# A decoder layer with a 128-step recurrence: residuals by TensorE, side work placed anew, and the first chunk split by feature halves

### What does this kernel compute?

```python
# x: (32, 128, 256); LN = layer norm over 256 features
x = x + RWKV(LN(x))                  # k, v, r projections, WKV scan, W_output
# cross attention, a recurrence over the 128 tokens, q = LN(x), k = v = ctx
r        = decay * r + ctx_t * ctx_t
retained = q_t * r
inp      = retained @ Wi.T + bi
gate     = sigmoid(inp @ Wg.T + bg)
blended  = gate * state + (1.0 - gate) * inp
state    = tanh(blended @ A.T + inp @ Bm.T)
x        = x + state @ Wo.T + bo
# feed-forward with quantised activations and ternary weights, inner size 1024
scale = 127.0 / clip(max(abs(h), axis=-1), 1e-05)          # activations
wscale = 1.0 / clip(mean(abs(w)), 1e-05)                    # weights
x = x + bitlinear(silu(bitlinear(LN(x), w_gate)) * bitlinear(LN(x), w_up), w_down)
```

### Which lines change?

- The first chunk's residual x is added by TensorE: x times the identity starts the sum of the attention output in PSUM, and statistics, norm and bias add read it there. The same is done for the last chunk's second residual; its bias-added x goes into PSUM at step 112, and `copy_state` copies the sum out later.
- The maximum of the centred x no longer goes through `scale_max`; the constants are folded elsewhere.
- In the first chunk transposition, retention product, `inp`, `gate` and `ginp` are done in two feature halves, each in its own bank.
- The second chunk's first norm goes from GpSimd to ScalarE; `mix_weights_now(1)`, `square_ctx(SECOND)`, `recurrence_weights` and several side pieces change places. In the third chunk's feed-forward (`late`), the second half's transposition, both evacuations, the down projection and the last residual are moved behind the last step. Numbers of warming matmuls change.

```diff
-SUM_AT = [1, 2, 4, 6, 7, 8, 9, 10, 11, 12, 13]
+SUM_AT = [0, 1, 2, 7, 8, 9, 10, 11, 12, 13, 14]
-CLIP_AT = [..., 31, 32, 34, 38, 43, 47, ...]
+CLIP_AT = [..., 31, 32, 38, 39, 44, 47, ...]
-TERNARY_AT = [..., 37, 38, 41, 44, 50, ...]
+TERNARY_AT = [..., 37, 39, 41, 45, 50, ...]
-FILL_AHEAD = [1, 2, 1, 2]
+FILL_AHEAD = [1, 2, 4, 2] + [1, 2, 1, 2] * 3
...
+            def residual_x(s):
+                wait(pe, s_kvr[0], s.c + 1)
+                pe.matmul(ps_x[0:s.n, 0:D], ident[0:s.n, 0:s.n], xin[0:s.n, s.c, :], start=True, stop=False)
+            def residual_state(s):
+                wait(pe, s_x2bo, s.c + 1)
+                wait(pe, s_xqT, s.c)
+                pe.matmul(ps_f[0:s.n, 0:D], ident[0:s.n, 0:s.n], x2bo[0:s.n, s.c], start=True, stop=False)
...
+            def kept_bank(h):
+                return (ps_x, ps_f)[h][:, 0:FIRST.n]
+            def inp_bank(m):
+                return (ps_x, ps_gu[1])[m][:, 0:FIRST.n]
+            def gate_bank(m):
+                return (ps_f, ps_gu[0])[m][:, 0:FIRST.n]
+            def from_half(bank, w, src, k, done):
+                for m in range(H):
+                    last = pe.matmul(bank(m), w[:, k, m * P:(m + 1) * P], src[FIRST.p][:, k, 0:FIRST.n], start=(k == 0),
+                                     stop=(k == H - 1))
+                    if k == H - 1:
+                        last.then_inc(done, 1)
+            def inp_from(k):
+                pe.wait_ge(s_ret, k + 1)
+                from_half(inp_bank, wi, ret, k, pe_inp)
+            def gate_from(k):
+                pe.wait_ge(s_inp, k + 1)
+                from_half(gate_bank, wg, inp, k, pe_gate)
+            def retained_half(h):
+                dve.wait_ge(pe_xn2T, h + 1)
+                dve.tensor_tensor(tokens(ret[s.p], s)[:, h], kept_bank(h).rearrange("p (t b) -> p t b", b=B),
+                                  rseg[s.set][:, h, :, 1:s.seg].rearrange("p b t -> p t b"), ALU.mult).then_inc(s_ret, 1)
+            def norm1_second():
+                act.wait_ge(s_nmean, 1)
+                act.activation(x_second[0:n], xin[0:n, SECOND.c, :], ACT.Identity, bias=nmean[p][0:n, 0:1])
+                act.wait_ge(s_norm[0], norm_at(SECOND, "root"))
+                act.activation(xn1[p][0:n], x_second[0:n], ACT.Copy, scale=rs[0][p][0:n, 0:1]).then_inc(s_xn[0], 1)
...
 # ScalarE
-                (scaled_first, 2, 1), (mix_weights_now, 0), (evac_k, FIRST), (mix_weights_now, 1),
+                (scaled_first, 2, 1), (mix_weights_now, 0), (evac_k, FIRST), (norm1_second,),
-                (evac_k, SECOND), (evac_inp, FIRST), (evac_gate, FIRST),
+                (evac_k, SECOND), (mix_weights_now, 1), (evac_inp_half, 0), (evac_inp_half, 1), (square_ctx, SECOND), (evac_gate_half, 0), (evac_gate_half, 1),
-             late: (20, silu_tanh, 3), (28, quantise_h, 0), (29, evac_hq, 0), (30, evac_hq, 1),
+             late: (20, silu_tanh, 3), (28, quantise_h, 0),
+             end: (evac_hq, CHUNKS[-2], 0), (evac_hq, CHUNKS[-2], 1), (take_silu_table,), ...
 # VectorE
-                (quotient, dve, FIRST), (retention, FIRST), (residual1, FIRST),
-                (stats2, FIRST), (norm2, dve, FIRST), (retained, FIRST), (recurrence_weights, 0),
-                (recurrence_weights, 1), (recurrence_weights, 2), (recurrence_weights, 3), (gated_inp, dve, FIRST),
+                (quotient, dve, FIRST), (retention, FIRST), (recurrence_weights, 0), (stats2, FIRST),
+                (first_residual_bias,), (norm2, dve, FIRST), (retained_half, 0), (retained_half, 1),
+                (recurrence_weights, 1), (recurrence_weights, 2), (gated_half, 0), (gated_half, 1),
+                (recurrence_weights, 3),
-             late: (28, quantise_h, 1), (31, residual3),
+             late: (28, quantise_h, 1),
-             end: (residual2, LAST), (stats3, LAST), (centre3, dve, LAST), (absmax3, LAST), (scale_max, LAST), (invert_max, LAST),
-                (scale_x, LAST), (quantise_x, LAST), (clamped_max, LAST), (hidden_last, LAST, 0),
+             end: (stats3, LAST), (centre3, dve, LAST), (absmax3, LAST), (invert_max, LAST),
+                (scale_x, LAST), (quantise_x, LAST), (clamped_max, LAST), (residual3, CHUNKS[-2]), (copy_state, LAST), (hidden_last, LAST, 0),
 # TensorE
-             late: (18, gate_up, 2), (19, gate_up, 3), (29, hidden_T, 0), (30, hidden_T, 1), (30, down, 0), (31, down, 1),
+             late: (18, gate_up, 2), (19, gate_up, 3), (30, hidden_T, 0),
-                + [(keep_warm, 8 * WARM_N), (att_out, FIRST, 0), (att_out, FIRST, 1),
-                (keep_warm, 6 * WARM_N), (norm2_T, FIRST), (keep_warm, 2 * WARM_N), (inp_mm, FIRST, 0),
-                (inp_mm, FIRST, 1), (keep_warm, WARM_N), (gate_mm, FIRST, 0), (gate_mm, FIRST, 1),
-                (preactivation, FIRST, 0, 0), (preactivation, FIRST, 0, 1),
-                (preactivation, FIRST, 1, 0), (preactivation, FIRST, 1, 1),
+                + [(residual_x, FIRST), (keep_warm, 4 * WARM_N), (att_out, FIRST, 0), (att_out, FIRST, 1),
+                (keep_warm, 4 * WARM_N), (norm2_T, FIRST), (inp_from, 0), (inp_from, 1), (gate_from, 0), (gate_from, 1),
+                (first_preactivation, False, 0), (first_preactivation, False, 1), (first_preactivation, True, 0),
+                (first_preactivation, True, 1),
-                (state_out, LAST, 0), (state_out, LAST, 1), (keep_warm, 12 * WARM_N, ps_rec[0]), (xq_T, LAST),
+                (state_out, LAST, 0), (state_out, LAST, 1), (hidden_T, CHUNKS[-2], 1), (down, CHUNKS[-2], 0),
+                (down, CHUNKS[-2], 1), (keep_warm, 7 * WARM_N, ps_rec[0]), (xq_T, LAST),
```

More of the change, by code:

```diff
@@ L76 @@
 GROUPS = T // GROUP
[L79 removed]
+FILL_AHEAD = [1, 2, 4, 2] + [1, 2, 1, 2] * 3
 KEEP_AFTER = [7, 8, 9, 7] + [7, 7, 9, 7] * 2 + [7, 7, 7, 7]
 def fill_step(j):
[L85 removed]
+    return GROUP * j - FILL_AHEAD[j]
 def keep_step(j):
@@ L218, in decoder_layer @@
         x2bo = sb("x2bo", [P, NCH, D])
-        xn1, x2, xn2, x3, xc3, ot = (pair(sb, n, [P, D]) for n in ("xn1", "x2", "xn2", "x3", "xc3", "ot"))
+        xn1, x2, xn2, x3, ot = (pair(sb, n, [P, D]) for n in ("xn1", "x2", "xn2", "x3", "ot"))
+        xc3 = pair(sb, "xc3", [P, D + 1])
+        x_second = sb("x_second", [P, D])
         st, mv, ve, rs = ([pair(sb, f"{n}{k}", [P, w]) for k in range(3)]
@@ L231, in decoder_layer @@
         xqm, xqT = pair(sb, "xqm", [P, D], F16), pair(sb, "xqT", [P, H, P], BF16)
-        am3, amd, amc, ramc, qs, sgh, hsc = (
-            pair(sb, n, [P, 1]) for n in ("am3", "amd", "amc", "ramc", "qs", "sgh", "hsc"))
+        am3, nmean, amc, ramc, qs, sgh, hsc = (
+            pair(sb, n, [P, 1]) for n in ("am3", "nmean", "amc", "ramc", "qs", "sgh", "hsc"))
         th = pair(sb, "th", [P, UW])
@@ L254, in decoder_layer @@
         s_sgh, s_hsc, s_dq = sems("s_sgh", "s_hsc", "s_dq")
-        s_amd, s_hcap = sems("s_amd", "s_hcap")
+        s_hcap = sem("s_hcap")
+        s_nmean, s_centred = sems("s_nmean", "s_centred")
         s_ab, s_prep, s_ahi, s_alo = sems("s_ab", "s_prep", "s_ahi", "s_alo")
@@ L333, in hidden_bank, with xq_bank, by_half @@
             return (*ps_gu, ps_a, ps_x)[u] if s is LAST else ps_gu[u % 2]
+        def xq_bank(s):
+            return ps_rec[LAST.p] if s is LAST else ps_f
+        def by_half(s):
+            return s.c + H
+        def kept_bank(h):
[4 more added lines that the diff above has]
+            return (ps_f, ps_gu[0])[m][:, 0:FIRST.n]
         def quarter(t, q):
@@ L391, in norm2 @@
         def norm2(eng, s):
-            normalise(eng, s, 1, x2[s.p][0:s.n], xn2[s.p][0:s.n])
+            normalise(eng, s, 1, ps_x[0:s.n, 0:D] if s is FIRST else x2[s.p][0:s.n], xn2[s.p][0:s.n])
         def gated_inp(eng, s):
-            wait(eng, s_tau, s.c + 1)
+            wait(eng, s_tau, by_half(s))
             w = slice(0, s.n)
@@ L401, in centre3 @@
             wait(eng, s_norm[2], norm_at(s, "mean"))
-            eng.tensor_scalar(xc3[s.p][0:s.n], x3[s.p][0:s.n], mv[2][s.p][0:s.n, 0:1], None, ALU.subtract)\
+            src = ps_f[0:s.n, 0:D] if s is LAST else x3[s.p][0:s.n]
+            eng.tensor_scalar(xc3[s.p][0:s.n, 0:D], src, mv[2][s.p][0:s.n, 0:1], None, ALU.subtract)\
                 .then_inc(s_xn[2], 1)
@@ L458, in _ @@
             pool.memset(amh[:, UNITS:], TINY)
+            for i in range(2):
+                pool.memset(xc3[i][:, D:], TINY)
             for k in SETS:
@@ L477, in rstd, with negated_mean @@
                 wait(pool, s_norm[k], norm_at(s, "mean"))
-                pool.tensor_tensor(ve[k][s.p][0:n], mv[k][s.p][0:n, 1:2], eps[0:n], ALU.add).then_inc(s_norm[k], 1)
+                if k == 2:
+                    pool.tensor_scalar(ve[k][s.p][0:n], mv[k][s.p][0:n, 1:2], LN_EPS, (Q_MIN / 127.0) ** 2, ALU.add, ALU.mult)\
+                        .then_inc(s_norm[k], 1)
+                else:
+                    pool.tensor_tensor(ve[k][s.p][0:n], mv[k][s.p][0:n, 1:2], eps[0:n], ALU.add).then_inc(s_norm[k], 1)
                 wait(pool, s_norm[k], norm_at(s, "eps"))
```

(146 more changed lines are left out.)

40 lines of the change are left out of this document (19 added, 21 removed).

### What does the profiler show before the change?

One profiled execution on the slowest core, in us unless ns is written; L12 is line 12 of the kernel. 1 busy time (PEld: TensorE's weight loads), 2 busy tenths in 40 slices (PEclk: granted clock), 3 DMA queues, 4 the chain that ended last, 5 costly groups with the idle time before them and its releaser, 6 DMA issues.

```text
span 166.8 us, 5729 instructions; the slowest of 8 cores (166.2 to 166.8 us)
## 1 busy us (share of the span) xinstructions
PE 152.2 (91%) x2251; PEld 119.0 (71%) x2251; DVE 126.7 (76%) x534; ACT 82.5 (49%) x299; POOL 58.9 (35%) x142
## 2 busy tenths in 40 slices
PE   0499769999999999999999999999999999999883
PEld 0396346887788979968999998769976666566441
DVE  5679585789886689999987999796765467764493
ACT  3565722866377776665444763323362433136241
POOL 3743490442355557852172843130203100000300
PEclk9999999999999999999999999999999999999999
DMA  3999980000000000000000000000000000000000
GB/s 58 269 297 364 316 302 5 2 6 0 4 0 6 4 0 4 2 4 0 4 2 4 4 0 4 31 4 2 4 4 0 6 31 4 0 6 31 0 0 31
DMA packets 3338, 7.57 MB, mean 45 GB/s; under 512 B 496, under 2 KB 1648, under 8 KB 2928
## 3 DMA queue, kind: packets, MB, share of 16 engines
q1 hardware_dynamic: 3312, 7.22, 14.0%
HBM read 6.69 MB, written 0.52 MB: 43 GB/s over the span
## 4 chain that ended last, share of the span: by engine, by line
PE 66%; DVE 22%; ACT 4%; issue 3%; DMA 2%; POOL 1%; DVEq 0%; ACTq 0%; POOLq 0%
PE ps_rec L1173 18%; PE ps_rec L1194 13%; PE ps_rec L1199 8%; PE ps_a L1252 6%; PE ps_x L1212 5%; PE ps_rec L1302 4%; DVE rec L982 3%; PE ps_gu L1344 3%; PE ps_f L1218 2%; DVE gs_hi L801 2%; DVE gs_lo L805 2%; PE ps_x L1384 2%; DMA xin<-in_x 2%; DVE pseg L962 2%; DVE st L909 1%
## 5 line engine op out<-in xcount | busy, mean ns | idle before, releaser
L1173 PE MATMUL ps_rec<-warm 128*128 128x376 f16 (+1 forms) x243 | 66.2, 347 | 0.0
L598 ACT ACTIVATE ps_ring<-ps_rec 128x8 f32<-128x8 f32 x127 | 20.6, 162 | 59.4 <-PE ps_rec L1199 56.0
L1194 PEld LDWEIGHTS ps_rec<-gs_hi,a_hi 128*128 128x128 f16 x508 | 31.6, 96 | 18.4 <-DVE gs_hi L801 15.0
L1194 PE MATMUL ps_rec<-gs_hi,a_hi 128*128 128x4 f16 x508 | 42.7, 169 | 0.9 <-DVE gs_hi L801 0.7
L1194 PE MATMUL ps_rec<-gs_hi,a_lo 128*128 128x4 f16 x508 | 41.3, 167 | 0.0
L801 DVE SCALAR_TENSOR_TENSOR gs_hi<-tau,ps_ring 128x8 f16<-128x8 f32 x127 | 21.2, 167 | 19.4 <-ACT ps_ring L598 17.8
L1194 PEld LDWEIGHTS ps_rec<-gs_hi,a_lo 128*128 128x128 f16 x508 | 32.7, 97 | 0.0
L1199 PE MATMUL ps_rec<-gs_lo,a_hi 128*128 128x4 f16 x508 | 32.8, 169 | 0.0
L805 DVE TENSOR_TENSOR_SCAN gs_lo<-ps_ring,gs_hi 128x24 f16<-128x24 f32 x127 | 26.2, 206 | 4.3
L1173 PEld LDWEIGHTS ps_rec<-warm 128*128 128x128 f16 x243 | 20.9, 97 | 8.3
L1199 PEld LDWEIGHTS ps_rec<-gs_lo,a_hi 128*128 128x128 f16 x508 | 21.3, 97 | 0.0
(11 more groups left out here) (201 smaller groups left out, 280.8 us busy)
## 6 DMA issues: line engine op xcount, KB each, us to landing
w_in<-in_gate SPq DMA_DIRECT2D x1, 1024.0 KB, 9.7
w_in<-in_up SPq DMA_DIRECT2D x1, 1024.0 KB, 12.0
w_in<-in_down SPq DMA_DIRECT2D x1, 1024.0 KB, 14.9
xin<-in_x SPq DMA_DIRECT2D x4, 128.0 KB, 10.0
cin<-in_ctx SPq DMA_DIRECT2D x1, 512.0 KB, 6.9
out<-ot SPq DMA_DIRECT2D x4, 128.0 KB, 1.7
wk<-in_wk SPq DMA_DIRECT2D x1, 256.0 KB, 4.5
wv<-in_wv SPq DMA_DIRECT2D x1, 256.0 KB, 4.9
```

The source lines that it names most:

```text
L598: act.activation(state, halves(ps_rec[s.p], s)[:, :, k * B:(k + 1) * B], ACT.Tanh, scale=1.0 / PRE_SCALE).then_inc(s_state, 1)
L1173: pe.matmul(spare[:, 0:w], warm[:, 0:P], warm[:, 0:w], start=not add, stop=True, skip_group_check=add)
L1194: pe.matmul(out(m), w[:, k2, m * P:(m + 1) * P], gs_hi[q][:, :, k2, 2], start=False, stop=False, skip_group_check=True)
```

### What were the times without the change?

| what | value |
|---|---|
| time, median of 3 runs | 168.92 us (168.69 to 169.03) |
| the profiled execution's own time | 168.64 us |
| its span, slowest core (all cores) | 166.8 us (166.2 to 166.8) |
| granted clock, all cores | 0.997 to 1.000 |
| busy in the span: PE, DVE, ACT, POOL | 91%, 76%, 49%, 35% |
| last preactivation matmul ahead of step 0 ends | 27.84 us |
| first matmuls of the last three steps begin | 148.90, 149.86, 151.32 us |
| `state_out` of the last chunk in the chain: from, to | 152.40, 153.28 us |

### Faster or slower?

Faster: a run takes 0.53% less time than it did.

| | before | after |
|---|---|---|
| time, median of 11 runs each | 168.92 us (168.67 to 169.20) | 168.07 us (167.34 to 168.79) |
| the profiled execution's own time | 168.64 us | 168.49 us |
| span of its slowest core (of its fastest) | 166.8 (166.2) | 166.7 (163.6) |

The ratio is 0.9947 (95% interval 0.9931 to 0.9962): faster by 0.85 us, where 2.6 were forecast. 168.07 lies above the range of 165.2 to 167.5.

The account below looks back on a forecast made before the run. The prediction took the kernel as one chain of waits before and after the steps, with TensorE setting 0.96 us per step between. Its terms, 1.5 + 0.5 + 0.5 + 0.1 = 2.6 us less, gave 166.3 us, range 165.2 to 167.5.

Parts of the forecast that it names:

- That TensorE's part of the start stays as fast: Before the steps: taken for granted in the 1.5 us, which halves stage times and overlaps them with matmuls.
- Start: 1.5 us less: Before the first step: residual add off the chain (0.46 us) and four stages halved, together 1.5 us less.
- That ScalarE is in time for the first chunk's halves: Before the steps: taken for granted in the 1.5 us; ScalarE's lateness was named only in the slower case, 169.5 us.
- a way to end slower: ScalarE late at first chunk's halves and early steps, final transposition over a microsecond later: 169.5 us; chance of slower 0.05.
- the term for residual and halves: Before the first step: first residual add leaves the chain and four stages are halved, 1.5 us less.
- The residual add off the chain, 0.46 us: Start: TensorE adds x in a wait and statistics read PSUM, saving 0.46 us with the hand-over.
- halves worth 1.06 us: Start, retention product to gated input: half of 2.33 us is 1.16, less about 0.1 for the late ungated preactivation.
- Steps: 0.5 us for the last step and 0.5 for early ones: Steps: hidden-layer evacuations leave the last step, 0.5 us; 0.5 back of some 1.8 lost in the first two chunks.
- End: 0.1 us: Behind the last step: residual add and scaling leave VectorE's chain, but TensorE's moved work and seven warming matmuls leave 0.1.

Follow-up runs that it names:

- both edits: Changed kernel with the start's warming matmuls put back and the mixing of the value weights moved behind the gate evacuations; 166.29 us, ratio 0.9834.

### Why was the prediction wrong?

The main cause of the outcome: the change thinned the useless matmuls that filled TensorE in the first 25 us, and on about three quarters of the cores (64 of 88 in 11 runs) the granted clock then fell from 1.00 to 0.50, in the profiled run at 22.6 to 23.5 us. It came back 3.4 us later on three cores of that run (mean clock 0.99), and 6.8 us later on the two slowest (0.978). The gate product and the preactivation in that stretch are on the chain of waits: the sixteen matmuls of the preactivation took 3.4 us there on the slowest core, and 1.8 on one at full clock. With these matmuls put back and nothing else changed, the kernel took 166.80 us instead of 168.07, and no core's clock fell; with them thinned in the kernel before and nothing else changed, that one took 170.87 us instead of 168.89.

The Trainium skill, "TensorE: Matmul & The Clock Gate", section "What's actually happening", says that a monitor sets the share of clock pulses by how busy the array was of late, and that its observation does not start anew with a kernel. The trace agrees with the first: 0.50 and 1.00 are the levels, and the fall follows the emptied stretch. The second would fit that the same program has 3 to 8 cores with a fall from run to run (spans of 163.2 to 167.0 us); no run here shows the monitor itself.

- **That TensorE's part of the start stays as fast (the step that failed).** "Start: 1.5 us less" was made of stage durations at full clock, and the fewer warming matmuls were noted for the end of the kernel only. Where the clock stayed full the first step began at 26.13 to 26.67 us, against 27.12 to 27.88 before: of the means of 26.4 and 27.5, 1.1 less. On the slowest core it began at 29.36 us, 1.9 later than the mean of before.
- **That ScalarE is in time for the first chunk's halves (a second step that failed, the smaller one).** The prediction named its lateness only as a way to end slower. The weight sums wait for the gate weights (18.4 to 19.1 us in the trace after), and the 0.80 us of mixing moved behind them made the first input evacuation wait until 22.7 to 23.4 us, with TensorE idle for 0.33 us on the fastest core and 0.72 on the slowest. The Trainium skill, "Perfetto Trace Analysis", section "Tensor Engine Instruction (MATMUL, LD_WEIGHTS)", calls ScalarE's queue strictly first in, first out; the trace agrees, since on the slowest core the mixing ran from 22.57 us and the evacuation behind it began at 23.36, though the first input half was there at 22.7. With the filling back, moving the mixing behind the gate evacuations took the time from 166.80 to 166.29 us. The same move without the filling brought four of five runs to 166.54 to 168.42 us, though 18 of their 32 spans still show a fall, nearly all of the short kind; so what the two repairs give does not add up, and either alone gives over half of what both give. The second chunk's norm, also moved to ScalarE, can hold the chain too: on one core of the kernel with the filling back ScalarE waited 2.27 us for it, and that core ended at 165.1 us where the median is 163.6. With the filling back and the mixing moved the first step began at 25.45 to 26.00 us, 1.8 before the mean of before: the term for residual and halves was sound, and somewhat small.
- **The residual add off the chain, 0.46 us, and halves worth 1.06 us.** Right in mechanism: the statistics read PSUM at 18.74 us on the slowest core after (19.17 on the slowest before), without an add ahead of them, and the first half's product with the retention took 0.37 us instead of 0.61 for both.
- **Steps: 0.5 us for the last step and 0.5 for early ones.** From the first tanh to `state_out` of the last chunk it is now 122.8 us on two cores (29.36 to 152.13, 26.13 to 148.93), before 124.4 (27.88 to 152.23): 1.6 less. By chunks, from one `state_out` to the next: 31.64 to 30.78, 31.41 to 31.03, 30.71 to 30.79 and 30.59 to 30.17 us. The last chunk gave 0.4 for 0.5; the first two gave 1.2 for 0.5. That term was undersized. Up to the end of the second chunk, five distances from one tanh to the next are over 1.05 us before (1.32, 1.30, 1.20, 1.14 and 1.46 us) and one after (1.11), on the slowest core of each; which of the moved pieces gave it was not tried.
- **End: 0.1 us.** Right: the residual add and the scaling left the chain, and the seven warming matmuls behind the moved third-chunk products ate what they had given (the quantised x was ready at 155.59 us, its transposition began at 156.12). From `state_out` to the end of the span it is 14.6 us before and after. With four of them instead of seven the transposition came 0.47 us earlier, and the kernel with the filling back and the mixing moved took 165.26 us instead of 166.29.

In sum, on cores with full clock the change did what it was forecast to do and more: 1.1 + 1.6 + 0.0 = 2.7 us, and their median span of 163.8 us is 2.9 under the 166.7 of before. But a kernel on eight cores is as slow as its slowest, and in every one of the 11 runs at least one core had a fall; the fall costs 1.5 us (165.3 against 163.8) or 2.8 (166.6). That the kernel with the filling back and the mixing moved took 166.29 us, almost the 166.3 forecast, is in part luck: the median span was 3.5 us under that of before (163.2 against 166.7), the device time 2.6, as it stood further above the spans than usual.

### What carries over to other kernels?

Matmuls that only fill TensorE are part of the timing: when a change shortens the waits between them, or removes some, look at the granted clock of every core in windows of a microsecond over that stretch, and remember that the unluckiest core sets the time. Where such filling stands ahead of a matmul on the chain, size it to end with the wait: too little cost 2.0 us here, three matmuls too many 0.5. Before a piece is moved ahead of an evacuation on the chain, ask what its engine waits for further up in its list, a load's landing above all.

### What did the runs show of the hardware?

- The distance from the slowest core's span to the device time was 1.8 us in all 11 runs of the changed kernel, but 2.4 to 2.9 in the four of the kernel with both edits, and 3.1 and 3.2 in two runs of the kernel before beside it. With three warming matmuls fewer at the end of the kernel it was 1.8 to 1.9 again. No trace here shows where it comes from.
